# Exponentials and low halves of an attention unit in instructions of 1024 columns instead of 512

**Profile.** How to read it: one execution, slowest core, us unless ns; L and a number is a source line. 1 busy time by engine, 2 the same in 40 slices (tenths; PEclk the granted TensorE clock), 3 DMA queues, 4 the chain that set the end, 5 groups by cost and what they waited for, 6 DMA issues and landing times.

```text
span 537.5 us, 17897 instructions
## 1 busy us (share of the span) xinstructions
PE 489.8 (91%) x6630; PEld 437.3 (81%) x6631; DVE 367.3 (68%) x858; ACT 371.6 (69%) x576; POOL 364.9 (68%) x373
## 2 busy tenths in 40 slices
PE   2979799999999999999778999989999999999993
PEld 2867688888888888888557899879898898989892
DVE  4799989898989988898996757534434434434431
ACT  1759999999899998988755576536455455555450
POOL 5386979798999999898997666634543544444433
PEclk9989989999999999999768999999999999999998
DMA  7951606154261626244255558867786776777522
GB/s 275 399 176 67 208 2 235 52 177 143 90 218 42 229 63 203 97 143 156 79 206 162 186 189 261 264 203 202 221 253 205 245 232 206 246 229 218 186 40 29
DMA packets 35040, 94.56 MB, mean 176 GB/s; under 512 B 4507, under 2 KB 24475, under 8 KB 27645
## 3 DMA queue, kind: packets, MB, share of 16 engines
q1 hardware_dynamic: 25812, 82.79, 44.3%
q0 software_dynamic: 8592, 10.81, 10.0%
q10 hardware_dynamic: 576, 0.14, 0.1%
HBM read 74.45 MB, written 19.28 MB: 174 GB/s over the span
## 4 chain that ended last, share of the span: by engine, by line
DMA 34%; PE 34%; issue 10%; POOL 10%; DVE 9%; ACT 1%; POOLq 0%; SPq 0%; ACTq 0%; DVEq 0%
DMA out<-yt,row_of 33%; PE j_bank L1656 11%; PE j_bank L1792 6%; PE st_bank L1869 4%; PE o_bank L1656 3%; PE max_pair L1848 3%; POOL table L624 2%; PE j_bank L1752 2%; POOL xg L691 2%; POOL pT L605 2%; DMA w2s<-in_wq 1%; POOL stage L650 1%; PE st_bank L1872 1%; PE j_bank L1816 1%; DVE amax L1124 1%
## 5 line engine op out<-in xcount | busy, mean ns | idle before, releaser
L702 POOL DMA_INDIRECT out<-yt,row_of x39 | 63.5, 1629 | 107.0 <-DMA out<-yt,row_of 91.4
L1494 DVE SCALAR_TENSOR_TENSOR hT<-hf,h_scale,hT 128x512 f16<-128x512 f32 x78 | 58.5, 752 | 86.4 <-ACT hT L986 86.4
L1656 PE MATMUL st_bank<-xsT,w_tile 128*128 128x128 f16 x1872 | 113.2, 220 | 0.3 <-issue 0.2
L1656 PEld LDWEIGHTS st_bank<-xsT,w_tile 128*128 128x128 f16 x1872 | 108.7, 99 | 2.3 <-issue 1.0
L1656 PE MATMUL o_bank<-w2s,hT 128*128 x936 | 108.7, 273 | 1.1 <-DVE yt L1503 1.1
L1656 PEld LDWEIGHTS o_bank<-w2s,hT 128*128 128x128 f16 x936 | 89.7, 98 | 11.6 <-issue 1.8
L980 ACT ACTIVATE hf<-st_bank,z_scale 128x512 f32<-128x512 f32 x78 | 52.9, 679 | 45.2 <-PE st_bank L1656 39.2
L605 POOL TENSOR_TENSOR pT<-pT 120x512 f16<-120x512 f32 x64 | 76.2, 1206 | 4.3 <-ACT pT L854 4.1
L986 ACT ACTIVATE hT<-hf,h_scale 128x512 f16<-128x512 f32 x78 | 56.3, 722 | 12.3 <-ACT hf L980 4.5
L650 POOL TENSOR_SCALAR stage<-stage,upw 128x512 f32<-128x512 f32 x32 | 57.6, 1800 | 4.4 <-ACT w_hi L953 4.3
L853 ACT ACTIVATE pT<-st_bank,exp_bias,logit_scale 120x512 f32<-120x512 f32 x64 | 50.0, 781 | 12.7 <-PE st_bank L1872 12.4
(11 more groups left out here) (218 smaller groups left out, 952.5 us busy)
## 6 DMA issues: line engine op xcount, KB each, us to landing
w_tile<-w_split SPq DMA_DIRECT2D x39, 1024.0 KB, 5.0
stage<-in_w SPq DMA_DIRECT2D x16, 1024.0 KB, 5.0
w_split<-w_hi SPq DMA_DIRECT2D x8, 512.0 KB, 2.8
w_split<-stage SPq DMA_DIRECT2D x8, 512.0 KB, 3.9
out<-x SPq DMA_DIRECT2D x17, 128.0 KB
xin<-in_x SPq DMA_DIRECT2D x8, 256.0 KB
w2s<-in_wkv SPq DMA_DIRECT2D x2, 1024.0 KB, 13.0
xres<-in_x SPq DMA_DIRECT2D x16, 128.0 KB, 2.2
```

Source lines behind the costliest of these rows:

```text
L702: pool.indirect_dma_start(out=out[0:rows], out_offset=bass.IndirectOffsetOnAxis(row_of[:, t:t + 1], 0), in_=yt[t % XG][:], in_offset=None, ...
L1494: nc.vector.scalar_tensor_tensor(out=hT[par][:, 1, 4 * a:4 * a + 4, :], in0=hf[par][:, 512 * a:512 * a + 512].rearrange("p (c n) -> p c n" ...
L1656: ins = pe.matmul(out, lhs[i](a), rhs[i](c), start=(i == 0 and a + c == 0), stop=(i == n - 1 and a == 1))
```

**Starting point.**

| what | value |
|---|---|
| median of 3 runs | 542.88 us (540.34 to 545.57) |
| the profiled execution's own time | 539.99 us |
| its span | 537.5 us |
| PE / PEld busy | 91% / 81% |
| DVE / ACT / POOL busy | 68% / 69% / 68% |
| L853 and L854, exponentials, 64 each | 50.0 us each |
| L605, low halves, 64 | 76.2 us |

**Task.**

```python
def xattn(x, context, w_q, w_kv, w_out, b_out):
    q = (x @ w_q).reshape(b, n, HEADS, DIM_HEAD)
    kv = (context @ w_kv).reshape(b, m, 2, HEADS, DIM_HEAD)
    k, v = (kv[:, :, 0], kv[:, :, 1])
    attn = jnp.einsum('bnhd,bmhd->bhnm', q, k) * scale
    attn = jax.nn.softmax(attn, axis=-1)
    out = jnp.einsum('bhnm,bmhd->bnhd', attn, v).reshape(b, n, INNER)
    return out @ w_out + b_out

x = x + jnp.tanh(g_xattn[0]) * xattn(_layernorm(x), ctx_1024, w_q, w_kv, w_out, b_out)
x = x + jnp.tanh(g_ffn[0]) * ffn(_layernorm(x), W1, W2, Wr)   # softmax router, top 2 of 8, silu experts
```

**Patch.** The two score banks become one tensor of two banks, st_pair. A unit's exponentials are two instructions over both banks instead of four over one bank each, and its low half is one GpSimd instruction instead of two. exp_done and pT_low become one semaphore each, so that whoever waited for both halves waits once, and whoever waited for one half waits for the unit. Each list keeps one of the two places of a unit: on ScalarE the second for unit 0 and the first for units 1 and 3 (unit 2 had both side by side); on GpSimd the first for units 3, 0, 1 and 2.

```diff
--- before.py
+++ after.py
@@ -296,7 +296,8 @@
 
         max_pair = ctx.enter_context(nc.psum_tensor("max_pair", [P, 2, 512], F32))
         max_bank = [max_pair[:, i, :] for i in range(2)]
-        st_bank = [pb(f"st_bank{i}") for i in range(2)]
+        st_pair = ctx.enter_context(nc.psum_tensor("st_pair", [P, 2, 512], F32))
+        st_bank = [st_pair[:, i, :] for i in range(2)]
         o_bank = pb("o_bank")
         j_bank = [pb(f"j_bank{i}") for i in range(JOB_BANKS)]
 
@@ -330,8 +331,8 @@
         max_full = sem("max_full")
         max_read = sem("max_read")
         st_full = sem("st_full")
-        exp_done = [sem(f"exp_done{h}") for h in range(2)]
-        pT_low = [sem(f"pT_low{h}") for h in range(2)]
+        exp_done = sem("exp_done")
+        pT_low = sem("pT_low")
         av_full = sem("av_full")
         norm_done = sem("norm_done")
         xb_done = [sem(f"xb_done{t}") for t in range(NT)]
@@ -597,13 +598,12 @@
                 ins.then_inc(const_done, 1)
                 pool.wait_ge(const_done, CONSTS)
 
-            def p_low(b, u, h):
+            def p_low(b, u):
                 if not 0 <= b < B:
                     return
                 g = UNITS * b + u
-                pool.wait_ge(exp_done[h], g + 1)
-                pool.tensor_tensor(pT[g % 2][:, 1, h, :], pT32[:, h, :], pT[g % 2][:, 0, h, :],
-                                   ALU.subtract).then_inc(pT_low[h], 1)
+                pool.wait_ge(exp_done, g + 1)
+                pool.tensor_tensor(pT[g % 2][:, 1], pT32[:], pT[g % 2][:, 0], ALU.subtract).then_inc(pT_low, 1)
 
             def residual(b, t):
                 if not 0 <= b < B:
@@ -711,24 +711,21 @@
                     add(t)
 
             for p in range(-8, B + 3):
-                p_low(p + 6, 2, 1)
                 scatter(p + 4, 1)
                 norm2_factors(p + 5)
-                p_low(p + 6, 3, 0)
+                p_low(p + 6, 3)
                 tile_add(p + 4, 2)
-                p_low(p + 6, 3, 1)
                 split_low(p + 7, 0, 1)
                 tile_gather(p + 6, 2)
                 tile_gather(p, 12)
                 split_low(p + 7, 0, 3)
                 norm_factors(p + 8, 0)
-                p_low(p + 7, 0, 0)
+                p_low(p + 7, 0)
                 tile_add(p + 1, 4)
                 find_rows(p + 1, 1)
                 tile_gather(p + 6, 3)
                 tile_add(p + 4, 3)
                 tile_add(p + 1, 5)
-                p_low(p + 7, 0, 1)
                 tile_gather(p + 4, 9)
                 find_rows(p + 4, 0)
                 tile_add(p + 5, 0)
@@ -736,9 +733,8 @@
                 split_low(p + 7, 1, 2)
                 tile_add(p, 7)
                 split_low(p + 7, 1, 3)
-                p_low(p + 7, 1, 0)
+                p_low(p + 7, 1)
                 tile_gather(p + 6, 4)
-                p_low(p + 7, 1, 1)
                 tile_add(p + 1, 6)
                 tile_add(p - 3, 8)
                 norm_factors(p + 8, 1)
@@ -754,7 +750,7 @@
                 norm_factors(p + 7, 2)
                 weight_low(p + 8, 2, 1)
                 tile_gather(p + 7, 1)
-                p_low(p + 7, 2, 0)
+                p_low(p + 7, 2)
                 tile_gather(p + 5, 8)
                 scatter(p + 5, 0)
                 tile_gather(p + 2, 11)
@@ -838,7 +834,7 @@
                 nc.scalar.activation(oT[t][:, 0, 4 * i:4 * i + 4, :], src[:].rearrange("p (c n) -> p c n", c=4),
                                      ACT.Copy).then_inc(job_high, 1)
 
-            def exps(b, u, h):
+            def exps(b, u):
                 if not 0 <= b < B:
                     return
                 g = UNITS * b + u
@@ -847,12 +843,12 @@
                     act.wait_ge(zero_done, 7)
                     act.wait_ge(scales_done, 1)
                 if g:
-                    act.wait_ge(pT_low[h], g)
+                    act.wait_ge(pT_low, g)
                 if g >= 2:
                     act.wait_ge(av_full, 2 * (g - 1))
-                nc.scalar.activation(pT32[:, h, :], st_bank[h][0:M, :], ACT.Exp, bias=exp_bias[0:M], scale=logit_scale[0:M])
-                nc.scalar.activation(pT[g % 2][:, 0, h, :], st_bank[h][0:M, :], ACT.Exp, bias=exp_bias[0:M],
-                                     scale=logit_scale[0:M]).then_inc(exp_done[h], 1)
+                nc.scalar.activation(pT32[:], st_pair[0:M], ACT.Exp, bias=exp_bias[0:M], scale=logit_scale[0:M])
+                nc.scalar.activation(pT[g % 2][:, 0], st_pair[0:M], ACT.Exp, bias=exp_bias[0:M],
+                                     scale=logit_scale[0:M]).then_inc(exp_done, 1)
 
             def gate_ratio(b):
                 if not 0 <= b < B:
@@ -1004,18 +1000,16 @@
                 q_high(p + 1, 3)
                 weight_max(p + 1, 3)
                 tile_hidden(p - 1, 0, 1)
-                exps(p, 0, 0)
                 q_high(p + 1, 1)
-                exps(p, 0, 1)
+                exps(p, 0)
                 split_high(p, 1, 0)
                 k_high(p + 1, 0)
                 v_high(p, 1)
                 weight_high(p, 3, 1)
                 o_high(p - 1, 0, 0)
-                exps(p, 1, 0)
+                exps(p, 1)
                 o_high(p - 1, 1, 1)
                 norm_x(p + 2)
-                exps(p, 1, 1)
                 tile_hidden(p - 21, 9, 1)
                 weight_high(p + 1, 1, 1)
                 tile_high(p - 8, 6)
@@ -1031,22 +1025,20 @@
                 tile_hidden(p - 13, 7, 1)
                 tanh_gates(p - 1)
                 q_high(p + 1, 2)
-                exps(p, 2, 0)
-                exps(p, 2, 1)
+                exps(p, 2)
                 weight_sum(p + 1, 0)
                 x_high(p + 2)
                 tile_hidden(p - 8, 5, 0)
                 tile_hidden(p - 3, 3, 0)
                 weight_sum(p + 1, 1)
                 weight_diagonals(p + 1)
-                exps(p, 3, 0)
+                exps(p, 3)
                 tile_hidden(p - 1, 1, 0)
                 weight_high(p + 1, 3, 0)
                 tile_hidden(p - 1, 1, 1)
                 weight_max(p + 2, 1)
                 tile_high(p, 0)
                 tile_hidden(p - 10, 6, 1)
-                exps(p, 3, 1)
                 tile_high(p - 13, 9)
                 tile_hidden(p - 10, 7, 0)
                 weight_high(p + 2, 0, 0)
@@ -1854,8 +1846,7 @@
                     return
                 g, hf = UNITS * b + u, u // 2
                 if g:
-                    for h in range(2):
-                        pe.wait_ge(exp_done[h], g)
+                    pe.wait_ge(exp_done, g)
                 else:
                     pe.wait_ge(zero_done, 8)
                     pe.wait_ge(const_done, CONSTS)
@@ -1876,8 +1867,7 @@
                 if not 0 <= b < B:
                     return
                 g = UNITS * b + u
-                for h in range(2):
-                    pe.wait_ge(pT_low[h], g + 1)
+                pe.wait_ge(pT_low, g + 1)
                 pe.wait_ge(job_free, JOBS.freed(("Va", "Vb")[u // 2], b))
                 if 2 * g + t:
                     pe.wait_ge(norm_done, 2 * g + t)
@@ -1920,8 +1910,7 @@
                 if not (isinstance(t, int) and t == 0):
                     pe.wait_ge(silu_done, t * 2 + a - 1)
                 elif a == 0:
-                    for h in range(2):
-                        pe.wait_ge(exp_done[h], UNITS * B)
+                    pe.wait_ge(exp_done, UNITS * B)
                 for q in range(4):
                     c = (4 * a + q) * P
                     ins = three(z_bank[a][:, q * P:(q + 1) * P],
```

**Estimate beforehand.** TensorE was taken to bound attention. Its wait about 0.5 us longer per batch, partly given back, gave 0 to +4 us over 8 batches, plus 0 to 1 us at the drain; taken as +2 us: 544.5 us, range 538 to 550.

**Outcome.** Change in run time: +1.6%.

The changed kernel takes 551.6 us (median of 10 runs, 545.93 to 562.06) against 543.19 us before (median of 10, 537.69 to 546.81). The ratio is 1.0155 with a 95% interval of 1.0101 to 1.021: slower by 1.5%, and the median lies just outside the range of 538 to 550 us. The profiled execution took 544.68 us with a span of 542.9 us, less than any of the ten, and its mean granted clock, 0.985, was the highest of all runs of this kernel (0.970 in the profile of before). So its steady part is read here, where the clock was 1.00 in both profiles, and not its total: the spans differ by 5.4 us, the medians by 8.4 us.

The account below looks back on a forecast made before the run.

Parts of the forecast that it names:

- What sets the pace: Attention part: TensorE sets the pace, busy 29.33 of 30 us, while ScalarE with 27.95 us has slack.
- Unit 2's wait: Unit 2's exponentials would need all of unit 1's low part, leaving GpSimd idle for 1 us.
- Where TensorE loses it: Ahead of the values product of unit 3, TensorE's wait of 0.67 us becomes about 0.5 us longer per batch.
- The savings: Per batch, joined exponentials save ScalarE 1 us and joined low parts save GpSimd 0.6 us.
- The other side: GpSimd's savings carry through the period and the 0.67 us wait closes: 537 us, 1.1% faster; over 1% faster had chance 0.14.
- The sum over 8 batches: Attention part: 0 to +4 us over 8 batches, 0 to 1 us more where attention drains, taken as +2 us.

**Why the prediction was wrong.**

The main cause of the slowdown is that ScalarE and GpSimd now hand probabilities to each other by whole units instead of halves, and so wait for each other in a loop in which neither had time to spare. The kernel before, with its instructions and its order left alone and only these waits made to cover both halves, took 557.09 us, a ratio of 1.0319 (1.0219 to 1.0419). With the low part joined as well, and the exponentials left as before, it was 547.32 us, 1.0115 (1.0028 to 1.0202), and GpSimd waited 8.7 us for exponentials in 120 us, against 0.4 us before. The whole change has 1.0155 (1.0101 to 1.021).

A second cause, about as large in a steady batch of the changed kernel, is where the joined exponentials stand in ScalarE's list. The order alone, with waits by halves, gave 548.3 us and a ratio of 1.0159. The two overlap and do not add: with two of these places mended the changed kernel took 547.07 us, ratio 1.0094, and a steady batch 31.50 us, so of the 1.79 us by which a batch had grown (30.72 to 32.51 us) 1.01 us were gone and 0.78 us stayed, with GpSimd still waiting 1.47 us ahead of unit 2.

TensorE's clock blurs these figures. In the kernel before with only its waits made by unit, TensorE stood idle for 1.7 to 2.7 us per batch ahead of the values product of unit 3, and behind one of these pauses its granted clock fell to about half for 3 to 4 us, and it was busy 1.64 us longer for the same products. Neither the changed kernel nor the kernel before has such a fall in its steady part, so it is no cause of the 1.79 us; but a part of the 557.09 us may be such falls. At a clock of 1.00 the waits by unit alone cost 1.2 to 2.0 us per batch (31.90 us against 30.72, and 32.89 against 30.90 two batches earlier).

Point by point:

- **What sets the pace.** The prediction said that TensorE paces the attention part, from 29.33 us busy in 30, and that ScalarE has slack; it then set GpSimd's new wait against savings elsewhere, as if only what reached TensorE through one wait counted. This is the step that failed. GpSimd was busy 28.14 of those 30 us. Four scatters per batch, each mostly with 0.17 to 0.31 us ahead of it that the profile calls issue, are half of the rest, and the other half are small gaps; in 120 us of the steady part GpSimd waited for another engine only 0.9 us in all. It had no more to give than TensorE, and it lies in a loop, read from the lists: low part of unit 1, exponentials and low part of unit 2, scatters, low part of unit 3, the values of unit 3 on TensorE, the Q products behind them, ScalarE, unit 0, the weight splits, and unit 1 again. The runs fit a loop in which an idle microsecond of GpSimd is about a microsecond of the period.
- **Unit 2's wait.** It said that the exponentials of unit 2 would wait for all of unit 1's low part and that GpSimd would then stand idle for 1 us. Both came: ScalarE waited 1.00 us and GpSimd 1.09 us. The sum behind it was wrong: it set the wait against savings and left 0.5 us per batch, of which the prediction thought that up to half might be given back. Measured were 1.79 us in a steady batch.
- **Where TensorE loses it.** The prediction put the added time into the wait ahead of the values product of unit 3, which was 0.67 us and was to grow by 0.5. After the change that wait is 0.29 us. TensorE waits for VectorE instead: 0.61 us ahead of a Q product, 0.42 us ahead of the transposes of O, 0.32 and 0.22 us elsewhere. Its idle time rose from 0.67 to 1.86 us in a steady batch, in places that the prediction did not look at.
- **Unit 0's wait.** The prediction had no such term. The joined exponentials stand behind the copy of Q1, whose product comes late in the loop, and GpSimd idled 0.95 us more per batch. With the wait ahead of unit 2 that is 2.04 us of idle time. Off it go 0.80 us for four low parts of 2245 ns instead of twice 1222 ns, and on top come 0.44 us for four scalings of weights on GpSimd of 1892 instead of 1782 ns (means of 100 to 230 us): 1.68 us, near the 1.79 us by which a steady batch grew. This sum is a reckoning of GpSimd's list and proves no cause, as one like it can be made for any engine; what shows the cause are the runs with one part of the change alone. Moving unit 0 ahead of that copy alone gave 552.36 us: the wait ahead of unit 0 was gone, and the one ahead of unit 2 was 1.91 us instead of 1.09.
- **Unit 1's place.** The prediction left it out too. Ahead of the copy of O the joined exponentials hold up VectorE by 0.55 us per batch, and TensorE behind it. Unit 0 moved ahead of the copy of Q1 and unit 1 behind the copy of O together brought 1.01 us per batch back; the second of these moves was not run by itself.
- **The savings.** It put a unit's exponentials at 2.55 us and a low part at 2.1 us. Measured were 2.30 to 2.31 us from start to end (two of 1.20 us that overlap by 0.1) against 2.79 before, and 2.13 us where nothing disturbs it, 2.216 us on average. ScalarE saved twice what was thought, in the place where it was worth nothing.
- **The other side.** The 537 us by which it could have been faster rested on the savings going round the period. A little does go round: the changed kernel with its low part in two instructions again takes 32.83 us for a batch at a clock of 1.00, so the joined one saves 0.32 us. The idle time goes round as well and is larger.
- **The sum over 8 batches.** The loss doesn't come eight times in the profiles: it is 6.6 us over the four batches of the steady part, what lies ahead of them can't be compared because of the clock, and at the last low part of attention the changed kernel is 8 us behind. (2 us on top of 542.88 us are 544.9 us, not 544.5; it changes nothing.)

The chances were 0.66 for within 1% and 0.20 for slower by more. The sign of the steady part was right; its size was over three times too small per batch, and the total four times, 2 us against 8.4.

**What to carry to other kernels.**

When two engines pass a buffer back and forth and both lists are nearly full, price a coarser hand-over by the loop that it closes and not by the engine with the highest busy share: ask of every engine on that loop whether it ever waits, and if it doesn't, count each new idle microsecond in full. Joining instructions and joining their semaphores are two changes; here the first saved 0.3 us per batch on GpSimd, and the second cost 1.2 to 2.0 us, both at a clock of 1.00. When two places in a list become one, look at what stood between them in both directions, what now comes later and what the joined piece now waits behind, and mend all places before judging: here one alone only moved the wait. And before lengths of a batch are compared between traces, look at the granted clock of each: a fall in one of four batches added 0.4 us to their mean.

**What the runs showed of the hardware.**

In these traces a subtraction of two SBUF operands on VectorE is held up by a GpSimd instruction for about its whole length. In the kernel after, timeline of both engines:

```profile
199.59 2.13 POOL L606 TENSOR_TENSOR pT<-pT 120x1024 f16<-120x1024 f32 x1
...
200.03 2.25 DVE L1339 SCALAR_TENSOR_TENSOR stage<-stage,upw,w_hi 128x512 f16<-128x512 f32 x1
```

VectorE's instruction began 0.44 us into GpSimd's and ended 0.56 us behind its end, 2.25 us in all. Before, it stood next to two GpSimd instructions of 512 columns; the timeline of the kernel before has:

```profile
164.66 1.02 DVE L1347 SCALAR_TENSOR_TENSOR stage<-stage,upw,w_hi 128x512 f16<-128x512 f32 x1
```

It took 1.02 us, and the GpSimd pair, from 163.99 us on, took 2.72 us instead of the 2.27 us that a pair took elsewhere, as if VectorE had gone in between the two. By the Trainium skill, page "SBUF — State Buffer", section "Who interferes with whom", a VectorE instruction with two SBUF inputs contends with a GpSimd instruction that reads SBUF, over a port pair whose use the page calls an exclusive lock. The trace agrees, with 2.25 us against 1.02 us. Here it was a side effect: with the low part in two instructions VectorE's group fell from 1640 to 1097 ns on average, and the kernel was still no faster.

TensorE's granted clock fell behind some short pauses in a part that is otherwise dense. In the kernel before with nothing but its waits made by unit, windows view, columns as in the other rows of this view (behind the length TensorE's busy time; the clock is the third value from the end):

```profile
172.00:173.00 1.00, 0.00 (x0) 0.00 (x0) 0.00 (x0) 1.00 (x3) 1.00 (x2) 1.00 0.00 0
...
174.00:175.00 1.00, 1.00 (x13) 0.78 (x10) 0.55 (x3) 0.35 (x1) 1.00 (x1) 0.51 0.00 0
...
176.00:177.00 1.00, 1.00 (x7) 0.81 (x6) 0.99 (x1) 0.00 (x0) 1.00 (x2) 0.50 0.00 0
177.00:178.00 1.00, 1.00 (x9) 0.94 (x8) 0.33 (x1) 0.96 (x2) 1.00 (x1) 0.79 0.00 0
```

TensorE had stood idle for 2.44 us, until 173.75 us; from 174 to near 178 us the granted clock was about 0.50, the lower of its two levels (1.2 GHz against 2.4 GHz), and TensorE was busy 1.64 us longer in this batch than in the next one for the same 456 products (31.86 against 30.22 us). The steady parts of four kernels have such pauses, twelve of 1.5 to 2.7 us, all ahead of the values product of unit 3; five were followed by a fall and seven were not, among these the longest. So the traces show the price of a fall, and not when it comes.
